# A graph and LSTM kernel on one Trainium2 core: other turns and banks at the LSTM's end, other orders around two batch norms, and x1 split for the last stage

## The chip, the cores and the metric

One core of one Trainium2 chip. The metric is the device time of one execution in microseconds (us). Engines: TensorE (PE, its weight loads PEld), VectorE (DVE), ScalarE (ACT), GpSimd (POOL), SyncE (SP, here only for DMAs).

## What is computed

x is [64 batches, 128 positions, 128 channels], adj is [128, 128].

```
h  = relu(adj @ relu(adj @ (x Wg0 + bg0)) Wg1 + bg1)
for p in 1..4:                        # LSTM over windows of p positions
    last = lstm(windows of h, p)      # gates i, f, g, o; h is updated
    h[last position of each window] = last
x1 = layernorm(x + h)                 # over 128 channels, per (batch, position)
A_hat = normalised adj + I
a   = A_hat @ x1
h1  = a W1.T + b1                     # 256 channels
hr  = relu(batchnorm(h1))             # statistics over all 64*128 rows
out = batchnorm(hr W2.T + b2)         # 128 channels, again over all rows
result = layernorm(x1 + out)
```

## The kernel before, in words

Data is held with channels (or positions) on the 128 partitions. The 64 batches make 16 groups of 4 (G = 16, GB = 4), a group is 128x512 numbers, one PSUM bank; groups go in 4 rounds of 4 (ITERS, Q). There are 8 banks. Each engine has its own program and runs it in order; the order between engines is made by semaphores, all written out by hand.

**LSTM.** Steps of the windows are laid in two slots, s = 0 (banks 0 to 3, one for each gate) and s = 1 (banks 4 to 7), of 25 steps each (SLOTS, STEPS); `turns()` (L97) gives the order in which steps of both slots alternate. A step (s, k) with j > 0 has on TensorE a first half of 12 products on the positions' inputs (three products for each of four gates, since each fp32 product is split in three single-pass ones, `split_products` L386), which waits only for the banks to be read, and a second half of 12 products on the state h of the step before of its slot. A step with j = 0 has 9 products and no second half. ScalarE reads the gates (L623), VectorE makes the cell (L945 to L952), ScalarE takes tanh (L684), VectorE makes h (L965) and splits it (L978, L980), or for the last step of a p = 4 window adds it to x (x_res, L976); `add_early` (L982, L986) adds the positions that p = 4 doesn't change.

While the p = 4 steps run (k from FIRST_P4 = 17), the first 8 groups of x + h are already transposed by TensorE (`to_nat` L459, 4 transposes of 128x128 into one bank, L461), copied out by ScalarE (`raw_group` L686) and measured by VectorE (`raw_stats` L1020). EARLY (L46) says in which step each is transposed and `early_bank` (L81) into which bank: bank c of the other slot, and the next step of that slot waits for the copy ahead of its first product (`early_before`, L477).

**Norms.** Layer norm 1 of round 0 has its root at L730 (ScalarE; a square root needs another function table than the gates), of round 1 at L733. `norm_round` interleaves per round on TensorE: transposes, aggregation (`aggregate` L503), first product (`first_product` L517); ScalarE copies (L693, L699) and VectorE takes statistics: `group_stats` (L1077) those of h1 for the first batch norm, `layer_norm` (L1082) those of rounds 2 and 3, with some groups' h1 statistics in between.

**Batch norm 1.** After all 32 statistics (L1071) both halves of 128 channels are aggregated (L1125) and their scale and shift worked out together in `bn_scalars` (L1102); ScalarE then makes hr (L774), TensorE the second product (L594), VectorE adds b2 into outT (L1130) and takes statistics of outT (L1133), group by group.

**Last stage.** After batch norm 2's scale and shift (L1118) the 16 groups of outT are normalised in place: groups 0 and 2 by VectorE (L1140), 1, 3, 4, 5 by ScalarE (L783), 6 to 15 by GpSimd (L376). TensorE adds x1 (an fp32 product with the identity, `add_x1` L578, L580) and outT times the centring matrix (L610) in one bank for each group: rounds 0 and 1 have their x1 laid ahead, rounds 2 and 3 get it when the bank's earlier group is scaled. VectorE takes statistics (L1150) and the factor (L1159 to L1178) for each unit of LAST_LN, six in all; ScalarE takes the roots (L790) and scales 14 of the groups (L797), VectorE two (L1185); SP writes each group out (L348).

Of the kernel before, what the change touches and what calls it, by code (L numbers as in the profile page):

```python
# [5 lines left out]
F32 = mybir.dt.float32  # L6
# [39 lines left out]
EARLY = {(1, FIRST_P4 + 4): (0, 1), (0, FIRST_P4 + 6): (2,), (1, FIRST_P4 + 5): (3,),  # L46
         (0, FIRST_P4 + 7): (4,), (1, FIRST_P4 + 6): (5,), (1, FIRST_P4 + 7): (6, 7)}
# [43 lines left out]
def early_before(s, k):  # L91

    last = EARLY.get(turn_before(s, k), ()) if (s, k) != (1, NSTEP - 1) else ()
    return max(last) + 1 if last else 0
# [26 lines left out]
def build(nc, xT_d, xs_d, mats_d, lw_d, vecs_d, out_d):  # L121
    ctx = ExitStack()
    with ctx:
# [45 lines left out]

        mats = sb("mats", [P, NMAT * P + 2 * HC * P])  # L170
# [58 lines left out]
        w2_read, st2_done = sem("w2_read"), sem("st2_done")  # L229
        centre_step = sem("centre_step")  # L230
# [56 lines left out]
        BN2_DVE, BN2_ACT = (0, 2), (1, 3, 4, 5)  # L287

        def bn2_ready(n):
            if n in BN2_DVE:  # L290
                return bn2_dve, BN2_DVE.index(n) + 1
            return (bn2_act, BN2_ACT.index(n) + 1) if n in BN2_ACT else (bn2_pool, n - 5)
# [59 lines left out]
        def _(pool):  # L352
# [20 lines left out]

            pool.wait_ge(bn_ready, 2)
            for n in range(6, G):
# [4 lines left out]
        def _(pe):  # L380
# [83 lines left out]
            def window_step(s, k):  # L464
# [123 lines left out]
            for r in range(ITERS):  # L588
                for q in range(Q):
                    if r:  # L590
                        pe.wait_ge(w2_read, (r - 1) * Q + q + 1)
                    for h in range(HC):
                        pe.wait_ge(hr_ready, r * (HC * Q) + (HC * q + h + 1))
                        last = nc.tensor.matmul(bank[q][:, :], w2T[:, h, :], hr[:, q, h, :],  # L594
                                                start=h == 0, stop=h == HC - 1)
# [20 lines left out]
        def _(act):  # L616
# [98 lines left out]
            for s, k in turns():  # L715
                window_gates(s, k)
                if (s, k) == (1, NSTEP - 2):
                    normalise(0, 1)
                elif (s, k) == (1, NSTEP - 1):
# [3 lines left out]
                if (s, k) == (1, NSTEP - 2):  # L723
# [520 lines left out]
```

## Time and profile before

| | us |
|---|---|
| three runs, median (lowest to highest) | 430.83 (429.93 to 431.45) |
| the profiled execution, its own time | 430.48 |
| its span, first to last instruction | 428.7 |
| TensorE busy | 412.4 (96%) |
| VectorE, ScalarE, GpSimd busy | 331.0, 294.2, 22.6 |
| mean granted TensorE clock | 0.997 of full speed |

An engine's idle time matters only where another engine waits for it, so the timeline of TensorE is read first, for its gaps and for what ended each. A line can be that of a helper. Matmuls are pipelined: their spacing, not their duration, is their cost. An fp32 product has two records (x8 for four products), an fp32r product one.

### The profile page before, as it was taken

The numbers are of one execution on the slowest core, as the hardware profiler recorded it, in microseconds if no ns is written. First come the engines' busy times: TensorE is split into PE (matmuls) and PEld (weight loads), VectorE is DVE, ScalarE is ACT, GpSimd is POOL, SyncE is SP. The second block draws the span as 40 slices with busy tenths as digits, with TensorE's granted clock in tenths as the row PEclk, the third lists the DMA queues.
The fourth block names the chain that finished last, engine by engine and source line by source line (L and its number), as shares of the span: only waits on it lengthen the run. The fifth ranks groups of instructions, "written<-read, shape, count | busy, mean of one in ns | idle before, by whom it ended". The sixth has DMA issues, their size and how long they took to land.

```text
span 428.7 us, 5730 instructions
## 1 busy us (share of the span) xinstructions
PE 412.4 (96%) x2082; PEld 328.9 (77%) x2082; DVE 331.0 (77%) x719; ACT 294.2 (69%) x534; POOL 22.6 (5%) x32
## 2 busy tenths in 40 slices
PE   9999999998999999999999999989999899899993
PEld 9999998986878888999998888868867555344762
DVE  5687768677787778778777788888699876688896
ACT  1466756686768767676767656666988988794376
POOL 2730000000000000000000000000000000000700
PEclk9999999999999999999999999999999999999998
DMA  8330300008100000000000000000000000000045
GB/s 296 136 99 1 99 2 0 2 0 341 52 0 2 1 1 2 0 2 0 0 2 0 2 1 0 2 1 0 2 0 2 2 0 2 0 0 0 2 167 224
DMA packets 5930, 15.44 MB, mean 36 GB/s; under 512 B 784, under 2 KB 1296, under 8 KB 5520
## 3 DMA queue, kind: packets, MB, share of 16 engines
q1 hardware_dynamic: 5616, 14.83, 9.3%
q8 instruction: 16, 0.26, 0.2%
q10 hardware_dynamic: 288, 0.26, 0.2%
q14 instruction: 10, 0.08, 0.1%
HBM read 10.90 MB, written 4.19 MB: 35 GB/s over the span
## 4 chain that ended last, share of the span: by engine, by line
PE 62%; DVE 23%; ACT 12%; issue 2%; DVEq 0%; ACTq 0%
PE bank L389 13%; PE bank L393 13%; PE bank L390 13%; PE bank L399 10%; PE bank L594 6%; PE bank L532 3%; ACT x L797 2%; DVE lnst L1150 2%; DVE x_res L986 2%; DVE hbuf L965 2%; ACT gg L684 1%; DVE cell L952 1%; DVE gi L950 1%; DVE st L1071 1%; PE bank L513 1%
## 5 line engine op out<-in xcount | busy, mean ns | idle before, releaser
L389 PE MATMUL bank<-h_hi,lw_lo 128*128 128x512 f32 (+1 forms) x182 | 70.9, 390 | 2.7 <-ACT x L688 1.6
L390 PE MATMUL bank<-h_hi,lw_hi 128*128 128x512 f32 (+1 forms) x182 | 70.8, 389 | 0.0
L393 PE MATMUL bank<-h_lo,lw_hi 128*128 128x512 f32 (+1 forms) x182 | 70.7, 388 | 0.0
L684 ACT ACTIVATE gg<-cell 128x512 f32<-128x512 f32 (+1 forms) x50 | 30.6, 613 | 53.5 <-DVE cell L952 39.8
L389 PE MATMUL bank<-hs_hi,lw_lo 128*128 128x512 f32 (+1 forms) x128 | 49.6, 388 | 1.1 <-DVE hs_hi L978 1.1
L623 ACT ACTIVATE gi<-bank,lbias 128x512 f32<-128x512 f32 (+1 forms) x66 | 44.0, 667 | 7.8 <-PE bank L393 6.3
L393 PE MATMUL bank<-hs_lo,lw_hi 128*128 128x512 f32 (+1 forms) x128 | 49.2, 385 | 0.0
L390 PE MATMUL bank<-hs_hi,lw_hi 128*128 128x512 f32 (+1 forms) x128 | 48.9, 382 | 0.0
L623 ACT ACTIVATE go<-bank,lbias 128x512 f32<-128x512 f32 (+1 forms) x66 | 44.6, 675 | 0.0
L623 ACT ACTIVATE gg<-bank,lbias 128x512 f32<-128x512 f32 (+1 forms) x66 | 44.3, 671 | 0.0
L389 PEld LDWEIGHTS bank<-h_hi,lw_lo 128*128 128x128 f32 x182 | 34.2, 188 | 10.5 <-ACT x L688 1.8
L393 PEld LDWEIGHTS bank<-h_lo,lw_hi 128*128 128x128 f32 x182 | 34.2, 188 | 6.9
L390 PEld LDWEIGHTS bank<-h_hi,lw_hi 128*128 128x128 f32 x182 | 34.2, 188 | 6.5
L965 DVE TENSOR_TENSOR hbuf<-go,gg 128x512 f32<-128x512 f32 (+1 forms) x36 | 24.0, 668 | 19.6 <-ACT gg L684 19.6
L399 PE MATMUL bank<-mats,ynat 128*128 128x128 f32 x256 | 30.5, 275 | 0.0
L399 PEld LDWEIGHTS bank<-mats,ynat 128*128 128x128 f32 x256 | 30.1, 192 | 0.6
L532 PE MATMUL bank<-aggT,mats 128*128 128x512 f32 x64 | 29.2, 597 | 0.5 <-ACT aggT L693 0.5
L594 PE MATMUL bank<-hr,mats 128*128 128x512 f32 x64 | 27.7, 594 | 1.5 <-ACT hr L774 1.5
L389 PEld LDWEIGHTS bank<-hs_hi,lw_lo 128*128 128x128 f32 x128 | 24.0, 188 | 6.0 <-DVE hs_hi L978 2.0
L393 PEld LDWEIGHTS bank<-hs_lo,lw_hi 128*128 128x128 f32 x128 | 24.0, 188 | 5.5 <-DVE hs_lo L980 1.2
L376 POOL TENSOR_SCALAR outT<-outT,bnsm 128x512 f32<-128x512 f32 x10 | 7.9, 805 | 373.8 <-DVE bnsm L1118 373.8
L623 ACT ACTIVATE gf<-bank,lbias 128x512 f32<-128x512 f32 (+1 forms) x32 | 21.1, 661 | 9.2 <-PE bank L393 8.5
(124 smaller groups left out, 772.0 us busy)
## 6 DMA issues: line engine op xcount, KB each, us to landing
x_res<-xs_dram SPq DMA_DIRECT2D x2, 2048.0 KB, 9.4
out_dram<-x SPq DMA_DIRECT2D x16, 256.0 KB, 2.0
xt_in<-xT_dram SPq DMA_DIRECT2D x15, 256.0 KB, 3.7
lw_raw<-lw_dram SPq DMA_DIRECT2D x1, 1536.0 KB, 8.4
mats<-mats_dram SPq DMA_DIRECT2D x1, 384.0 KB, 5.3
lw_raw<-lw_dram SPq DMA_DIRECT2D x1, 256.0 KB, 5.1
xt_in<-xT_dram ACTq DMA_DIRECT2D x1, 192.0 KB, 3.3
mats<-mats_dram SPq DMA_DIRECT2D x1, 192.0 KB, 3.0
```

Source lines behind the costliest of these rows:

```text
L389: nc.tensor.matmul(out, lw_lo[:, wk, cols], hi, start=start, stop=False)
L390: nc.tensor.matmul(out, lw_hi[:, wk, cols], hi, start=False, stop=False)
L393: return nc.tensor.matmul(out, lw_hi[:, wk, cols], lo, start=False, stop=stop)
L399: last = nc.tensor.matmul(bank[q][:, k * P:(k + 1) * P], data[:, q, k * P:(k + 1) * P], moving, start=True, stop=True)
L532: nc.tensor.matmul(w1_bank(r, q, h)[:, :], w1T[:, h, :], aggT[:, q, :], start=True, stop=True).then_inc(w1_done, 1)
L594: last = nc.tensor.matmul(bank[q][:, :], w2T[:, h, :], hr[:, q, h, :], start=h == 0, stop=h == HC - 1)
L623: nc.scalar.activation(out, src, ACT.Tanh if g == TANH_G else ACT.Sigmoid, bias=lbias[:, p - 1, g:g + 1]).then_inc(done, 1)
L684: nc.scalar.activation(gg[:, s, 0:n], cell[:, s, 0:n], ACT.Tanh).then_inc(w.tanh_ready, 1)
L797: last = nc.scalar.activation(x1[:, r * Q * GB + c, :], sum_bank(r, q)[:, k * P:(k + 1) * P], ACT.Copy, scale=lnsm[:, r % 2, 4, c:c + 1])
L965: V.tensor_tensor(h_places(s, k)[0], wb(go[:, s, :], p), wb(gg[:, s, :], p), ALU.mult).then_inc(w.h_full, 1)
L986: V.tensor_tensor(early(x_res, half, i), early(x_res, half, i), early(hT, half, i), ALU.add).then_inc(early_sum, 1)
L1150: ln2.then(V.bn_stats(lnst[:, r % 2, q * GB + k, :], sum_bank(r, q)[:, k * P:(k + 1) * P]))
```

## The change

1. **Turns and early groups.** `turns()` gives (1, 21) right behind (1, 20), and from k = 22 on the slots alternate, so that (0, 24) stands between (1, 23) and (1, 24). EARLY is laid anew; early groups take the banks from the top (3 - c of the other slot), so a step waits for their copies ahead of its last gates only; the transposes wait until the step before has that bank read. ScalarE's root of round 0 stands behind (0, 23), `normalise(0, 1)` behind (1, 23), `normalise(0, 2)` behind (0, 24); VectorE splits h at once in these steps.
2. **Statistics of h1** are taken later: two groups instead of four ahead of the end of round 2's layer norm, then group 2, and two instead of two in round 3's; the rest behind.
3. **Batch norm 1** goes half by half; hr of round 0 is made half by half too, and the second products follow that order.
4. **Batch norm 2's statistics** are taken from the bank, ahead of adding b2; the last group's b2 is added by ScalarE, and b2 enters the shift.
5. **Last stage.** GpSimd splits x1 of groups 8 to 15 into two fp32r parts while the second products run, and TensorE adds it with two single-pass products. Of outT, VectorE normalises group 0 in four pieces and group 2, ScalarE 1, 3 to 7, 14, 15, GpSimd 8 to 13. VectorE takes some groups' statistics ahead of `last_factor`, and ScalarE's last root stands ahead of `scale_group(4, 1)`.

```diff
@@ -43,8 +43,8 @@
-EARLY = {(1, FIRST_P4 + 4): (0, 1), (0, FIRST_P4 + 6): (2,), (1, FIRST_P4 + 5): (3,),
-         (0, FIRST_P4 + 7): (4,), (1, FIRST_P4 + 6): (5,), (1, FIRST_P4 + 7): (6, 7)}
+EARLY = {(0, FIRST_P4 + 5): (0,), (1, FIRST_P4 + 5): (1, 2), (0, FIRST_P4 + 6): (3,),
+         (1, FIRST_P4 + 6): (4,), (0, FIRST_P4 + 7): (5,), (1, FIRST_P4 + 7): (6, 7)}
@@ -78,31 +78,28 @@
-def early_bank(s, k, c):
-    return 1 + c if (s, k) == (1, NSTEP - 1) else 4 * (1 - s) + c
-def turn_before(s, k):
-    return (1, k - 2) if s == 0 else (0, min(k + 1, NSTEP - 1))
...
-        if k < FIRST_P4 - 1:
+        if k < FIRST_P4 - 1 or k > FIRST_P4 + 4:
...
-    yield 1, NSTEP - 1
+        if k == FIRST_P4 + 4:
+            yield 1, k
+TURNS = tuple(turns())
+def turn_before(s, k):
+    return TURNS[TURNS.index((s, k)) - 1]
+def early_bank(s, c):
+    return 4 * (1 - s) + 3 - c
@@ -371,8 +374,20 @@
+            for q in range(Q):
+                pool.wait_ge(*x1_ready(ITERS - 1, q))
             pool.wait_ge(bn_ready, 2)
-            for n in range(6, G):
+            nc.gpsimd.tensor_copy(ident_r[:, :], ident[:, :]).then_inc(ident_r_ready, 1)
+            for c in range(G // 2):
+                own = x1[:, batches(G // 2 + c), :].rearrange("p b d -> p (b d)")
+                nc.gpsimd.tensor_copy(x1_hi[:, c, :], own).then_inc(x1_hi_ready, 1)
+                pool.wait_ge(x1_hi_ready, c + 1)
+                nc.gpsimd.tensor_tensor(x1_lo[:, c, :], own, x1_hi[:, c, :].bitcast(F32),
+                                        ALU.subtract).then_inc(x1_split, 1)
+            pool.wait_ge(bn_ready, 3)
+            for n in BN2_POOL:
@@ -474,12 +489,13 @@
-                if early_before(s, k):
-                    pe.wait_ge(raw_out, early_before(s, k))
+                laid = EARLY.get(turn_before(s, k), ()) if k else ()
...
+                    if 3 - c < len(laid):
+                        pe.wait_ge(raw_out, laid[3 - c] + 1)
@@ -487,9 +503,8 @@
-                    pe.wait_ge(win[of].gate_read, min(gates_before(of, ko) + early_bank(s, k, c) % 4 + 1,
-                                                      gates_before(of, ko + 1)))
-                    to_nat(n, early_bank(s, k, c))
+                    pe.wait_ge(win[of].gate_read, gates_before(of, ko) if n == 0 else gates_before(of, ko) + 4 - c)
+                    to_nat(n, early_bank(s, c))
@@ -497,13 +512,14 @@
-            for s, k in turns():
+            for s, k in TURNS:
...
-                    pe.wait_ge(raw_out, min(EARLY_ROUNDS * Q, 6 + q))
+                    if q >= 2:
+                        pe.wait_ge(raw_out, 7 if q == 3 else 8)
@@ -585,28 +601,48 @@
...
+            for h in range(HC):
                 for q in range(Q):
+                    pe.wait_ge(hr_ready, h * Q + q + 1)
+                    last = second_product(q, h)
+                    if h == HC - 1:
+                        last.then_inc(w2_done, 1)
...
-                pe.wait_ge(w2_read, G - Q + q + 1)
+                if q < Q - 1:
+                    pe.wait_ge(w2_read, G - Q + q + 1)
+                else:
+                    pe.wait_ge(w2_last, 1)
                 add_x1(1, q)
+            def add_x1_parts(r, q):
+                c = (r - 2) * Q + q
+                pe.wait_ge(x1_split, c + 1)
+                nc.tensor.matmul(sum_bank(r, q)[:, :], ident_r[:, :], x1_hi[:, c, :], start=True, stop=False)
+                nc.tensor.matmul(sum_bank(r, q)[:, :], ident_r[:, :], x1_lo[:, c, :], start=False, stop=False)
             pe.wait_ge(centre_step, 2)
+            pe.wait_ge(ident_r_ready, 1)
...
-                        add_x1(r, q)
+                        add_x1_parts(r, q)
                     n = r * Q + q
-                    pe.wait_ge(*bn2_ready(n))
+                    if n:
+                        pe.wait_ge(*bn2_ready(n))
                     for k in range(GB):
+                        if n == 0:
+                            pe.wait_ge(bn2_dve, k + 1)
@@ -712,23 +748,22 @@
-            for s, k in turns():
+            for s, k in TURNS:
                 window_gates(s, k)
-                if (s, k) == (1, NSTEP - 2):
-                    normalise(0, 1)
-                elif (s, k) == (1, NSTEP - 1):
+                if (s, k) == (1, NSTEP - 1):
...
-                if (s, k) == (1, NSTEP - 2):
+                for step in EARLY:
+                    if turn_before(*step) == (s, k):
+                        for c, n in enumerate(EARLY[step]):
+                            raw_group(n, early_bank(step[0], c))
+                if (s, k) == (0, FIRST_P4 + 6):
+                    ln_root(0, ln_var, ln_sd)
+                elif (s, k) == (1, FIRST_P4 + 6):
+                    normalise(0, 1)
+                elif (s, k) == (0, FIRST_P4 + 7):
                     normalise(0, 2)
...
@@ -763,23 +798,33 @@
...
+            bn_root(1, 0)
+            bn_root(2, 1)
+            for h in range(HC):
+                act.wait_ge(bn_ready, h + 1)
                 for q in range(Q):
...
+            act.wait_ge(st2_done, G)
+            nc.scalar.activation(outT[:, grp(G - 1)], bank[Q - 1][:, :], ACT.Identity,
+                                 bias=vecs[:, V_B2:V_B2 + 1]).then_inc(w2_last, 1)
+            bn_root(3, 2)
+            act.wait_ge(bn_ready, 3)
+            def second_norm(n):
@@ -798,12 +843,17 @@
+            for n in (1, 3, 4, 5, 6):
+                second_norm(n)
             last_root(0)
+            second_norm(7)
...
+            second_norm(14)
...
+            second_norm(15)
@@ -812,8 +862,8 @@
+            last_root(5)
             scale_group(4, 1)
-            last_root(5)
@@ -1040,31 +1090,28 @@
-                    left = None
                 step_full(s, k)
-                if j == p - 1 and (s, k) not in ((1, FIRST_P4 + 3), (1, NSTEP - 1)):
-                    left = left or (s, k)
-                else:
-                    if left:
-                        step_parts(*left)
+                left = (s, k) if j == p - 1 and k <= FIRST_P4 + 3 and (s, k) != (1, FIRST_P4 + 3) else None
+                if not left:
...
-                if (s, k) == (0, FIRST_P4 + 5):
-                    raw_stats(0, 1)
-                elif (s, k) == (1, FIRST_P4 + 4):
-                    raw_stats(2)
-                elif (s, k) == (0, FIRST_P4 + 6):
+                if (s, k) == (1, FIRST_P4 + 4):
+                    raw_stats(0)
+                elif (s, k) == (0, FIRST_P4 + 5):
+                    raw_stats(1, 2)
+                elif (s, k) == (1, FIRST_P4 + 5):
...
-                elif (s, k) == (1, FIRST_P4 + 5):
+                elif (s, k) == (0, FIRST_P4 + 6):
...
+                    raw_stats(5)
+                elif (s, k) == (0, FIRST_P4 + 7):
                     normalise(0, 0)
-                    raw_stats(5)
@@ -1084,61 +1131,75 @@
-                    if q < 2:
+                    if q < len(behind):
...
-            group_stats(0, 1)
-            layer_norm(2, (2, 3))
-            group_stats(4)
-            layer_norm(3, (5, 6))
-            group_stats(*range(7, G))
+            group_stats(0)
+            layer_norm(2, (1,))
+            group_stats(2)
+            layer_norm(3, (3, 4))
+            group_stats(*range(5, G - 1))
...
+            w1_stats(G - 1, 0)
+            first_aggregate(0)
+            bn_variance(0, None, 1)
+            w1_stats(G - 1, 1)
+            bn_factors(0, vecs[:, V_G1:V_G1 + 1], vecs[:, V_BE1:V_BE1 + 1], 1)
+            first_aggregate(1)
+            bn_variance(1, None, 2)
+            bn_factors(1, vecs[:, V_G1 + 1:V_G1 + 2], vecs[:, V_BE1 + 1:V_BE1 + 2], 2)
...
+                V.bn_stats(st2[:, g, :], bank[g % Q][:, :]).then_inc(st2_done, 1)
+                if g < G - 1:
+                    V.tensor_scalar(outT[:, grp(g)], bank[g % Q][:, :], vecs[:, V_B2:V_B2 + 1], None,
+                                    ALU.add).then_inc(w2_read, 1)
...
+            for k in range(GB):
+                second_norm(slice(k * P, (k + 1) * P))
+            second_norm(grp(2))
@@ -1196,15 +1257,18 @@
+            last_stats(3, 0)
             last_factor(2)
-            last_stats(3, 0, 1, 2, 3)
+            last_stats(3, 1, 2, 3)
             last_variance(3)
+            last_stats(4, 0)
...
-            last_stats(4, 0, 1)
+            last_stats(4, 1)
             last_variance(4)
+            last_stats(5, 2)
             last_factor(4)
-            last_stats(5, 2, 3)
+            last_stats(5, 3)
```

## Rows read from the trace of the kernel before

**Rows 1.** Timeline of TensorE: start us, us, engine, line; idle before it, and its releaser.
```profile
272.01 0.40 PE L389 MATMUL bank<-h_hi,lw_lo 128*128 128x512 f32 x1
...
274.88 0.39 PE L389 MATMUL bank<-hs_hi,lw_lo 128*128 128x512 f32 x1
...
279.75 1.05 PE L461 MATMUL bank<-ident,x_res 128*128 128x128 f32 x8
282.44 0.51 PE L389 MATMUL bank<-h_hi,lw_lo 128*128 128x512 f32 x1 [1.64 <-ACT x L688]
...
311.71 0.50 PE L389 MATMUL bank<-hs_hi,lw_lo 128*128 128x512 f32 x1 [0.99 <-DVE hs_hi L978]
...
316.62 3.66 PE L532 MATMUL bank<-aggT,mats 128*128 128x512 f32 x8
...
335.62 0.71 PE L461 MATMUL bank<-ident,x_res 128*128 128x128 f32 x4 [1.29 <-DVE x L1028]
...
368.12 27.73 PE L594 MATMUL bank<-hr,mats 128*128 128x512 f32 x64 [1.50 <-ACT hr L774]
395.69 3.60 PE L580 MATMUL bank<-x,ident 128*128 128x512 f32 x8
400.07 7.38 PE L610 MATMUL bank<-centre,outT 128*128 128x128 f32 x64 [0.79 <-DVE outT L1140]
```

**Rows 2.** Timeline of VectorE from the LSTM's end to the first batch norm.
```profile
277.26 0.69 DVE L976 TENSOR_TENSOR x_res<-x_res,hbuf 128x512 f32<-128x512 f32 x1
...
324.03 2.47 DVE L1071 BATCH_NORM_STATS2 st<-h 128x6 f32<-128x512 f32 x4
...
364.68 1.03 DVE L1125 BATCH_NORM_AGGREGATE mv<-st 128x2 f32<-128x96 f32 x2
```

**Rows 3.** Timeline of ScalarE in the LSTM's last steps and at the first batch norm.
```profile
297.24 0.63 ACT L684 ACTIVATE gg<-cell 128x512 f32<-128x512 f32 x1 [1.69 <-DVE cell L952]
...
298.78 1.28 ACT L704 ACT_TABLE_LOAD   x1
...
302.19 0.68 ACT L623 ACTIVATE gi<-bank,lbias 128x512 f32<-128x512 f32 x1
...
310.29 1.65 ACT L710 ACTIVATE x<-x,lnsm 128x128 f32<-128x128 f32 x4
...
367.25 19.86 ACT L774 ACTIVATE hr<-h,bnsm 128x512 f32<-128x512 f32 x28 [1.10 <-DVE bnsm L1118]
```

**Rows 4.** Timeline of VectorE from the last second product on.
```profile
395.89 0.75 DVE L1130 TENSOR_SCALAR outT<-bank,vecs 128x512 f32<-128x512 f32 x1 [0.24 <-PE bank L594]
396.68 0.69 DVE L1133 BATCH_NORM_STATS2 st<-outT 128x6 f32<-128x512 f32 x1
...
401.24 1.78 DVE L1150 BATCH_NORM_STATS2 lnst<-bank 128x6 f32<-128x128 f32 x8 [0.48 <-PE bank L610]
403.06 0.61 DVE L1159 SCALAR_TENSOR_TENSOR lnsm<-lnst 128x8 f32<-128x8 f32 x1
...
407.49 0.17 DVE L1159 SCALAR_TENSOR_TENSOR lnsm<-lnst 128x8 f32<-128x8 f32 x1
...
413.19 3.25 DVE L1150 BATCH_NORM_STATS2 lnst<-bank 128x6 f32<-128x128 f32 x16
```

**Rows 5.** L1140 and L376 by source: durations ns min/median/max, first and last start us.
```profile
L1140 DVE TENSOR_SCALAR outT<-outT,bnsm x2: 546/734/921, 399.4 to 399.8; 128x512 f32<-128x512 f32 x2
...
L376 POOL TENSOR_SCALAR outT<-outT,bnsm x10: 758/762/1036, 399.4 to 406.6; 128x512 f32<-128x512 f32 x10
```

**Rows 6.** Timeline of ScalarE in the last stage.
```profile
413.30 4.23 ACT L797 ACTIVATE x<-bank,lnsm 128x128 f32<-128x128 f32 x16 [0.66 <-DVE lnsm L1178]
...
424.85 1.14 ACT L797 ACTIVATE x<-bank,lnsm 128x128 f32<-128x128 f32 x4 [0.57 <-DVE lnsm L1178]
```

**Rows 7.** Timeline of GpSimd and of VectorE while GpSimd splits the LSTM's weights.
```profile
23.17 1.78 POOL L364 TENSOR_TENSOR lw_lo<-lw_raw,lw_hi 128x512 fp32r<-128x512 f32 x1
...
23.72 0.68 DVE L900 SCALAR_TENSOR_TENSOR g_lo<-bank,g_hi 128x512 fp32r<-128x512 f32 x1
```

More of the change, by code:

```diff
@@ L168, in build @@
         outT = at("outT", 96, [P, G * NT])
+        x1_hi = at("x1_hi", 144, [P, G // 2, NT], F32R)
+        x1_lo = at("x1_lo", 160, [P, G // 2, NT], F32R)
+        ident_r = at("ident_r", 176, [P, P], F32R)
         mats = sb("mats", [P, NMAT * P + 2 * HC * P])
@@ L1033, in _ @@
             left = None
-            for s, k in turns():
+            for s, k in TURNS:
                 p, _, _, j = STEPS[s][k]
@@ L1092, in layer_norm, with bn_variance @@
                 normalise(r, 0)
-            group_stats(0, 1)
-            layer_norm(2, (2, 3))
-            group_stats(4)
-            layer_norm(3, (5, 6))
-            group_stats(*range(7, G))
+            group_stats(0)
[3 more added lines that the diff above has]
+            group_stats(*range(5, G - 1))
             bst = Steps(dve, bn_step)
-            def bn_scalars(c0, n, g0, be0, count):
-                v, sd, r, t, neg = (bnsm[:, k, c0:c0 + n] for k in range(5))
-                scale = bnsm[:, 6, c0:c0 + n]
-                mean, var = mv[:, c0:c0 + n, 0], mv[:, c0:c0 + n, 1]
+            def bn_variance(c, shift, count):
+                mean, var = mv[:, c, 0:1], mv[:, c, 1:2]
@@ L1107, in bn_scalars @@
                 bst.settle()
-                V.tensor_scalar(v, var, EPS, None, ALU.add).then_inc(bn_var, 1)
-                bst.then(V.tensor_scalar(neg, mean, -1.0, None, ALU.mult))
+                V.tensor_scalar(bnsm[:, 0, c:c + 1], var, EPS, None, ALU.add).then_inc(bn_var, 1)
+                if shift is None:
+                    bst.then(V.tensor_scalar(bnsm[:, 4, c:c + 1], mean, -1.0, None, ALU.mult))
+                else:
+                    bst.then(V.tensor_scalar(bnsm[:, 4, c:c + 1], mean, -1.0, shift, ALU.mult, ALU.subtract))
@@ L1110, in bn_scalars, with bn_factors @@
                 dve.wait_ge(bn_var, count)
-                inverse(bst, v, t)
+                inverse(bst, bnsm[:, 0, c:c + 1], bnsm[:, 3, c:c + 1])
+            def bn_factors(c, gamma, beta, count):
+                v, sd, r, t, neg, _, scale, shift = (bnsm[:, k, c:c + 1] for k in range(8))
                 dve.wait_ge(bn_sd, count)
                 root_inverse(bst, sd, r, t)
-                bst.then(V.tensor_tensor(scale, r, vecs[:, g0:g0 + n], ALU.mult))
+                bst.then(V.tensor_tensor(scale, r, gamma, ALU.mult))
@@ L1115, in bn_scalars @@
                 bst.settle()
-                for c in range(n):
-                    shift, beta = bnsm[:, 7, c0 + c:c0 + c + 1], vecs[:, be0 + c:be0 + c + 1]
-                    last = V.scalar_tensor_tensor(out=shift, in0=bnsm[:, 6, c0 + c:c0 + c + 1],
-                                                  scalar=bnsm[:, 4, c0 + c:c0 + c + 1], in1=beta,
-                                                  op0=ALU.mult, op1=ALU.add)
-                last.then_inc(bn_ready, 1)
-            dve.wait_ge(st1_done, HC * G)
@@ L1124, in _, with first_aggregate @@
-            for h in range(HC):
-                bst.then(V.bn_aggr(mv[:, h, :], st1[:, h, :, :].rearrange("p a s -> p (a s)")))
-            bn_scalars(0, HC, V_G1, V_BE1, 1)
+                V.scalar_tensor_tensor(out=shift, in0=scale, scalar=neg, in1=beta, op0=ALU.mult,
+                                       op1=ALU.add).then_inc(bn_ready, 1)
+            def first_aggregate(h):
+                dve.wait_ge(st1_done, HC * (G - 1) + h + 1)
+                bst.then(V.bn_aggr(mv[:, h, :], st1[:, h, :, :].rearrange("p a s -> p (a s)")))
@@ L1128, in _ @@
+            w1_stats(G - 1, 0)
[6 more added lines that the diff above has]
+            bn_factors(1, vecs[:, V_G1 + 1:V_G1 + 2], vecs[:, V_BE1 + 1:V_BE1 + 2], 2)
             for g in range(G):
                 dve.wait_ge(w2_done, g + 1)
-                V.tensor_scalar(outT[:, grp(g)], bank[g % Q][:, :], vecs[:, V_B2:V_B2 + 1], None,
-                                ALU.add).then_inc(w2_read, 1)
@@ L1138, in _, with second_norm @@
-            dve.wait_ge(bn_ready, 2)
-            for n in BN2_DVE:
-                V.tensor_scalar(outT[:, grp(n)], outT[:, grp(n)], bnsm[:, 6, 2:3], bnsm[:, 7, 2:3],
+            bn_variance(2, vecs[:, V_B2:V_B2 + 1], 3)
+            bn_factors(2, vecs[:, V_G2:V_G2 + 1], vecs[:, V_BE2:V_BE2 + 1], 3)
+            dve.wait_ge(bn_ready, 3)
+            def second_norm(own):
+                V.tensor_scalar(outT[:, own], outT[:, own], bnsm[:, 6, 2:3], bnsm[:, 7, 2:3],
                                 ALU.mult, ALU.add).then_inc(bn2_dve, 1)
+            for k in range(GB):
+                second_norm(slice(k * P, (k + 1) * P))
```

61 lines of the change are left out of this document (24 added, 37 removed).

## The prediction

> **What bounds the kernel now.** I read the timeline of TensorE first. Its products follow each other closely for nearly the whole span, so I looked for its gaps: 1.64 and 0.99 us in the LSTM's last steps, 1.29 at 335.62, 1.50 ahead of the second products (368.12) and 0.79 ahead of the last stage (400.07) [rows 1]. Up to 400 a microsecond is won only where one of these closes. Then the timeline of VectorE behind 400: it takes the statistics of the last stage without a gap, 16 of them in 3.25 us [rows 4], and ScalarE behind it is full as well, 16 scalings in 4.23 us [rows 6]. There VectorE and ScalarE set the end, not TensorE. All sums are against the profiled execution (430.48 us, span 428.7), which lies 0.35 under the median of the runs, 430.83; I add the 0.35 at the end.
>
> **Turns and early groups.** Products of a first half come every 0.239 us: 12 from 272.01 to 274.88 [rows 1]. Now (1, 21)'s nine and (0, 22)'s twelve stand one behind the other there, with the second half of (0, 22) moved behind: 272.01 + 21 x 0.239 = 277.0. Then come the transposes of group 0, which need the x_res add of (1, 20). That one keeps its place in VectorE's order: 277.26 + 0.69 = 277.95 [rows 2]. So TensorE waits 1.0, transposes (0.4: 8 take 1.05 in the row with their tail), does the second half (2.8), and is at 281.2 where before it was at 282.44 [rows 1]. One group is transposed later than before, 0.4; the gain so far is 0.85, of the 1.64. Both copies into the first banks were the cause of the 1.64, and with the top banks that cause is gone; what is late next is that add.
>
> The next thing late is ScalarE's root with a table load on either side. Behind (0, 23) it has tanh, which VectorE's cell holds near 297.2 [rows 3], a copy, two loads of 1.28, the root, then four gates of (1, 23) 0.57 apart, the last 0.69 long: 297.2 + 0.5 + 0.6 + 2.8 + 1.7 + 0.7 = 303.5. Group 5's transposes now wait for the last of these gates, as its bank is the fourth one (before: the first). TensorE is there after 281.2 + 6.5 + 2 x 6.1 + 2.9 = 302.8 (steps with two, one, one early groups, and a first half). It waits 0.7. I take the load's price from its row; the wait can be 0 if tanh comes earlier and 1.5 if VectorE, which now splits h at once and takes statistics, holds it longer.
>
> From 303.5: transposes and second half of (0, 24) 3.2, first half of (1, 24) 2.9, two groups 0.9, so (1, 24)'s second half starts at 310.5 with h long made. Before it started at 311.71. But the first aggregate must be copied by ScalarE behind (0, 24)'s tanh (about 310.3), two copies 1.1, a normalisation in four pieces 1.6 [rows 3], four gates 2.4 and the copy 0.6. That is 316.4; the first product stood at 316.62 [rows 1]. The two gaps close and a new wait of about 1.3 opens in front of that product. **Gain 0.2**; VectorE's statistics of groups 6 and 7 come at the same time as before. Bounds: 2.6 (both gaps gone, nothing new) and -1.2.
>
> **Statistics of h1 later.** TensorE waits 1.29 at 335.62 for VectorE's normalised x1 [rows 1], the end of a VectorE stretch without gaps from 316 on. Four statistics of h1 took 2.47 with their tail, 0.60 each [rows 2]; ahead of that point now stand four instead of eight, 2.4 less. The wait goes whole: **gain 1.3**. What is late next is TensorE itself. The moved statistics are covered by VectorE's idle time behind 351, where it waits for ScalarE's h1 ahead of each. If they were not done in time, batch norm 1 would begin up to 2.4 later.
>
> **Batch norm 1.** Before: last statistic, both aggregates 1.03 (364.68) [rows 2], one set of scalars, hr at 367.25, first product 368.12. Now half 0 is aggregated one statistic earlier, but ScalarE's program has the roots of both halves ahead of its first hr, and the second root waits for VectorE's half 1: aggregate 0 at 363.8, its variance 364.4 to 364.6, last statistic to 365.4, factor 0.86 (an estimate: five small steps that wait for each other, of about 0.17 each, as the one of rows 4), aggregate 0.56, variance 0.17, root 0.2: hr at 367.05. **Gain 0.2**, not the 1.0 that an hr at half 0's factor would give. The second products of half 0 (0.43 x 2 each, from 27.73 for 64) outlast the factor of half 1, so nothing waits there.
>
> **Batch norm 2.** With statistics straight from the bank the b2 addition leaves the chain behind the last product: 396.68 - 395.89 = **0.8 gained** [rows 4]. The last group's addition goes to ScalarE, 0.6, beside VectorE's aggregate, and the last x1 product waits for it: it would start at 397.9, the copy is there at 397. Free.
>
> GpSimd's splitting (8 pairs, an estimate of 1.9 each: the subtraction's 1.78, which holds a wait of some 0.5, and a copy of 0.6) runs from 368 to 384 beside the second products. VectorE's two operations in each 1.72 us period now need 1.3.
>
> SP's program and its 16 output transfers are untouched; they follow the scalings.
>
> **Last stage.** Against its start: VectorE's two in-place operations and GpSimd's block each other. Alone GpSimd's takes 0.76, the first took 1.036; VectorE's took 546 ns and then 921 [rows 5], the second ending just behind GpSimd's first. Small scalar_tensor_tensor operations wait too: 0.61 at 403.06, 0.17 once GpSimd is done [rows 4]. Now VectorE has five such operations, so piece 1 ends at 399.65, pieces 2 to 4 each behind one of GpSimd's, at 400.4, 401.1, 401.9, group 2 at 402.9; statistics start at 402.8 instead of 401.24, 1.6 later. But GpSimd, with six groups instead of ten, is done at 404.3, ahead of the small operations, which lost 0.44 + 0.46 + 0.19 + 0.52 = 1.6 between 403 and 406.7. The first factor comes out at 406.5, before 406.66; ready for the second 0.15 earlier too. The rows show the two taking turns; whether they always do, two operations of VectorE can't say (rival E). The Trainium skill, page "SBUF — State Buffer", section "SBUF: two separate sides", has the port pair of the two engines held exclusively for a whole instruction by whichever starts first, with no turns promised: by that alone the pieces could stand behind all of GpSimd's groups and the sum would be 0.6 instead of 2.4.
>
> TensorE's 16 records of x1 products become single-pass ones: 0.86 (3.60 for 8 records, with the tail) against 2 x 0.235 each, 0.39 x 8 = 3.1 us of TensorE. VectorE took the statistics without a gap behind it, so this is worth nothing on the path. The reordering puts 0.8 of statistics ahead of factors 2, 3 and 4: the factor of round 1 comes 0.55 later, ScalarE's ten remaining scalings of a group (1.0 each) [rows 6] start at 413.84 instead of 413.30, and earlier last roots give back 0.5. ScalarE: 413.84 + 4.0 + 0.9 + 3.0 + 0.8 + 1.0 + 0.4 + 2.0 + 0.1 = 426.05; before 424.85 + 1.14 = 425.99. **Loss 0.1.**
>
> **Sum:** 0.2 + 1.3 + 0.2 + 0.8 - 0.1 = 2.4. 430.48 - 2.4 = 428.1, and with the 0.35 **428.4 us**.
>
> **Rivals.**
> A. The LSTM's end closes for good: VectorE's x_res add and ScalarE's tanh come early enough, the 2.6 of both gaps are gained, 2.4 more: 426.0. For it: VectorE has slack in most steps. Against: the add's own time in the trace. 0.20.
> B. The last steps get worse: the table loads and the wait for the fourth bank add up, VectorE falls behind by immediate splits; 1.4 lost on my 0.2: 429.8. 0.16.
> C. TensorE bounds the last stage after all and its 3.1 us come out: 425.3. Against: VectorE's statistics without gaps. 0.08.
> D. Slower: GpSimd's splitting holds VectorE beside the second products. Place: the 9 periods from 368 to 384. VectorE's slack there is 1.72 - 1.30 = 0.42 in a period; if each b2 addition waited a whole subtraction (1.3), a period would be 2.6, 0.86 x 9 = 7.7 lost: 436.1. It decides from 0.42 of waiting per period, and from 0.69 the total is slower than before. Against: an operation with a bank as source took 0.68 within GpSimd's subtraction [rows 7], and bank statistics kept their pace in the last stage. 0.04.
> E. No turns in the last stage: GpSimd's six groups go ahead of pieces 2 to 4, 399.5 + 6 x 0.76 + 0.6 = 404.6, statistics 1.8 later than I take: 430.2. Against: the 921 ns operation got in behind one of GpSimd's. 0.04.
> The forecast has the rest, 0.48.
>
> **Numbers.** The range 426.0 to 429.8 takes in A and B and leaves out C, D and E, 0.16. About 0.3% (1.3 us) is what a measurement of this kernel can tell from no change: faster means under 429.5. The forecast, A and C lie there, 0.76, and of B a small part: 0.79. Same takes the rest of B and E: 0.16. Slower is D and a little of B: 0.05.
>
> **What would show it.** In the changed kernel's timeline of TensorE: a wait of about 1.0 ahead of the first early transposes, one below 1 ahead of group 5's, a wait ahead of the first W1 product; no gap near 335; second products starting some 1.7 earlier; the scale of batch norm 2 some 2.5 earlier. VectorE's pieces of group 0 would stand 0.75 apart, TensorE would have gaps in the last stage, and the time from batch norm 2's shift to the end would be as before within 0.5. I am wrong if that stretch shrinks by a microsecond or more, if the second products run slower than 0.86 each, or if the first W1 product moves by more than 1.

## The result and the profile after

The changed kernel takes 426.72 us (median of 4 runs, 426.56 to 427.69) against 430.86 (4 runs, 429.93 to 431.45) for the kernel before, beside it: ratio 0.9915, interval [0.9892, 0.9937]. So the kernel is faster, clear of the spread of the runs, by just under one per cent. The forecast was 428.4, range 426.0 to 429.8: the median lies in the range, 1.7 below the forecast. The profiled execution took 426.75 (span 424.9).

TensorE's timeline after, from the step where the programs begin to differ; lines between stand for others that start without idle time:

```profile
271.44 0.40 PE L404 MATMUL bank<-h_hi,lw_lo 128*128 128x512 f32 x1
...
277.64 0.68 PE L476 MATMUL bank<-ident,x_res 128*128 128x128 f32 x4 [1.05 <-DVE x_res L1026]
...
303.12 0.71 PE L476 MATMUL bank<-ident,x_res 128*128 128x128 f32 x4 [0.56 <-ACT go L659]
...
315.80 3.70 PE L548 MATMUL bank<-aggT,mats 128*128 128x512 f32 x8 [0.68 <-ACT aggT L729]
...
350.04 1.98 PE L548 MATMUL bank<-aggT,mats 128*128 128x512 f32 x4 [0.48 <-ACT aggT L729]
...
365.49 27.73 PE L605 MATMUL bank<-hr,mats 128*128 128x512 f32 x64 [1.20 <-ACT hr L806]
393.06 3.60 PE L596 MATMUL bank<-x,ident 128*128 128x512 f32 x8
396.50 8.06 PE L646 MATMUL bank<-centre,outT 128*128 128x128 f32 x64
...
411.12 0.50 PE L630 MATMUL bank<-x_hi,ident_r 128*128 128x512 f32 x1 [1.16 <-ACT x L842]
```

Against [rows 1] the gaps 1.64, 0.99, 1.29 and 0.79 are gone; 1.05, 0.56 and 0.68 are new, and 1.16 in the last stage. The forecast had the first three new ones as 1.0, 0.7 and 1.3.

VectorE around the second batch norm's shift, after, from its last statistics of outT on (the five operations at 395.97 are the four pieces of group 0 and group 2 whole):

```profile
393.26 0.70 DVE L1185 BATCH_NORM_STATS2 st<-bank 128x6 f32<-128x512 f32 x1 [0.37 <-PE bank L605]
...
395.72 0.22 DVE L1167 SCALAR_TENSOR_TENSOR bnsm<-bnsm,vecs 128x1 f32<-128x1 f32 x1
395.97 2.24 DVE L1197 TENSOR_SCALAR outT<-outT,bnsm 128x128 f32<-128x128 f32 x5
398.34 1.78 DVE L1211 BATCH_NORM_STATS2 lnst<-bank 128x6 f32<-128x128 f32 x8
400.16 0.17 DVE L1220 SCALAR_TENSOR_TENSOR lnsm<-lnst 128x8 f32<-128x8 f32 x1
400.25 0.17 DVE L1221 TENSOR_TENSOR lnsm<-lnst 128x8 f32<-128x8 f32 x1
400.45 0.55 DVE L1223 SCALAR_TENSOR_TENSOR lnsm<-lnsm 128x8 f32<-128x8 f32 x1
...
402.22 0.12 DVE L1237 SCALAR_TENSOR_TENSOR lnsm<-lnsm 128x8 f32<-128x8 f32 x1
402.37 0.17 DVE L1239 SCALAR_TENSOR_TENSOR lnsm<-lnsm 128x8 f32<-128x8 f32 x1
```

The shift is ready at 395.94 (before 399.34), the statistics start 2.40 behind it (before 1.90), and the first factor ends 6.60 behind it. Before it ended 7.32 behind, at 406.66. Three of the small operations that lead to it, in the kernel before:

```profile
403.78 0.63 DVE L1162 SCALAR_TENSOR_TENSOR lnsm<-lnsm 128x8 f32<-128x8 f32 x1
...
405.62 0.31 DVE L1176 SCALAR_TENSOR_TENSOR lnsm<-lnsm 128x8 f32<-128x8 f32 x1
405.96 0.69 DVE L1178 SCALAR_TENSOR_TENSOR lnsm<-lnsm 128x8 f32<-128x8 f32 x1
```

The first scalings of the last stage, by ScalarE, before and then after:

```profile
406.69 2.17 ACT L797 ACTIVATE x<-bank,lnsm 128x128 f32<-128x128 f32 x8 [2.04 <-DVE lnsm L1178]
```

```profile
402.57 2.17 ACT L842 ACTIVATE x<-bank,lnsm 128x128 f32<-128x128 f32 x8 [0.62 <-DVE lnsm L1239]
```

I cut each profiled execution at four places: the first product of a half step at 271.44 (272.01 before), the first W1 product, the first second product, the end of the shift.

| stretch, us | before | after | gain | forecast |
|---|---|---|---|---|
| start to the half step | 272.01 | 271.44 | 0.57 | 0 |
| to the first W1 product (LSTM's end) | 44.61 | 44.36 | 0.25 | 0.2 |
| to the second products (h1's statistics, batch norm 1) | 51.50 | 49.69 | 1.81 | 1.5 |
| to the shift (batch norm 2) | 31.22 | 30.45 | 0.77 | 0.8 |
| to the end (last stage) | 29.31 | 29.00 | 0.31 | -0.1 |

Ahead of the half step both programs are the same. Without that first row the change gives 3.14, and the forecast was 2.4. So 0.74 has to be explained, and the 0.57.

### The profile page after: what moved, and what is told of

It reads as the page before. It is cut to its first block, busy times and chain, and to the rows that moved or that the text cites. A ratio compares the mean times of both kernels' runs of the same rounds, so it can differ in the third digit from the quotient of the medians.

```text
span 424.9 us, 5771 instructions
## 1 busy us (share of the span) xinstructions
PE 408.4 (96%) x2082; PEld 327.9 (77%) x2082; DVE 328.0 (77%) x728; ACT 296.4 (70%) x540; POOL 34.3 (8%) x45
## 4 chain that ended last, share of the span: by engine, by line
PE 61%; DVE 21%; ACT 13%; issue 2%; DMA 1%; DVEq 0%; ACTq 0%
PE bank L404 12%; PE bank L408 12%; PE bank L405 12%; PE bank L414 10%; PE bank L605 7%; PE bank L548 6%; PE bank L529 3%; ACT x L842 2%; ACT gg L720 2%; DVE lnst L1211 2%; DVE hbuf L1015 2%; DVE cell L1002 2%; DVE x_res L1036 2%; DVE gi L1000 2%; ACT x L746 1%
```

## The experiments

The medians of one and the same kernel differ by 0.4 (the changed kernel: 426.72 and 427.15), so what a part is worth is read from the stretches of the table; these repeat within 0.06 in every kernel that has the same program there.

Four kernels ran beside the kernel before at 430.49 (429.96 to 431.12).

**The statistics of h1 alone**, in the kernel before:

```
-group_stats(0, 1); layer_norm(2, (2, 3)); group_stats(4); layer_norm(3, (5, 6)); group_stats(*range(7, G))
+group_stats(0);    layer_norm(2, (1,));   group_stats(2); layer_norm(3, (3, 4)); group_stats(*range(5, G))
```

> The kernel before with only the statistics of h1 moved later (four instead of eight ahead of batch normalised group of round 2, the rest behind the last W1 products). Theory P (the prediction): the wait of 1.29 us of TensorE at 335.62 goes whole and nothing takes its place: 1.3 faster than before, 429.5; the first transposes of round 3 start at about 334.3, the second products at 366.8. Rival T (the changed kernel's trace, where the same place is reached 1.4 earlier against the first W1 product and 1.5 by the next wait at 350): the piece is worth 1.5, 429.3. Rival Z: the statistics come out at the end as a later batch norm 1, 0 to 0.3 faster.

429.11 us, ratio 0.9962 [0.9950, 0.9974]. First W1 product to second products: 49.95 instead of 51.50, so 1.55, and the other stretches are unchanged. TensorE's timeline in it at that place:

```profile
330.61 3.60 PE L532 MATMUL bank<-aggT,mats 128*128 128x512 f32 x8
...
334.05 0.61 PE L461 MATMUL bank<-ident,x_res 128*128 128x128 f32 x4
```

The transposes no longer wait and start 0.16 ahead of the modelled end of the product before them (334.21); behind the wait, four of them took 0.71 [rows 1], here 0.61. So the wait listed as 1.29 was worth 1.29 + 0.16 + 0.10 = 1.55. The two small terms are read from the lines, not tested apart. Theory T holds; P had the mechanism and was 0.25 short. The changed kernel has another 0.25 in this stretch (49.69), the gain of batch norm 1.

**The LSTM's end as before**, in the changed kernel (EARLY, turns, the banks, and the order in which ScalarE and VectorE issue there).

```
-for s, k in TURNS:      # k > FIRST_P4 + 4: (1, k) right behind (0, k)
+for s, k in turns():    # (1, k - 1) behind (0, k) to the end
```

> The changed kernel with the LSTM's end as before (turns, early groups, their banks and the order of ScalarE and VectorE there), all else kept. Theory P: this part is worth 0.2 us, so 426.9 against 426.7. Rival A of the prediction, in part: it is worth what the start of its first W1 product shows, 0.82 earlier in the changed kernel's trace, 427.5. Rival N (nothing): the 0.57 by which the two traces differ ahead of 268 us, where both programs are the same, is variation between executions, and in this kernel's own trace the same point lies anywhere between. The first W1 product, counted from the second half of (1, 20) ahead of it, tells: 0.25 later than in the changed kernel by P, 0.8 by A.

427.55 us, ratio 0.9937 [0.9919, 0.9954]. Its half step starts at 272.65, its first W1 product at 317.29: 44.64, against 44.36 with the change. The part is worth 0.25 to 0.3, P. The later stretches are those of the changed kernel (49.65, 30.45, 29.00).

**x1 not split.** GpSimd's loop of `tensor_copy` and `subtract` is left out, and

```
-add_x1_parts(r, q)
+add_x1(r, q)
```

> The changed kernel without the splitting of x1: the last stage adds x1 of rounds 2 and 3 in one product of full precision each, as before (two passes' records of 0.43 us each on TensorE instead of two single ones of 0.23), and GpSimd's 17 operations beside the second products are gone. Theory P: TensorE is not what bounds the last stage, 0 to 0.4 us slower than the changed kernel: 426.7 to 427.1, and the second products keep their 0.86 each. Rival C of the prediction: TensorE's 3.1 us are what the last stage lives on, 429 to 430. Rival D: GpSimd's splitting held VectorE beside the second products; without it these come earlier and the kernel is faster than 426.4.

427.12 us, ratio 0.9925 [0.9912, 0.9938]. Its last stage takes 29.12 instead of 29.00: splitting x1 is worth 0.12. TensorE's period for a group is 1.75 us in it (the centring products at 406.13, 407.88, 409.63) and 1.35 in the changed kernel, 0.40 x 8 = 3.2 us less of TensorE's time, and 0.12 of it reaches the end. Rival C falls. The stretch of the second products is 30.45 with GpSimd's 17 operations beside it and without them: rival D falls.

**Group 0 in one piece.**

```
-for k in range(GB): second_norm(slice(k * P, (k + 1) * P))
+second_norm(grp(0))
```

> The changed kernel with group 0 of batch norm 2 normalised by VectorE in one operation, as before, instead of four. In the changed kernel's trace the four take 1.79 us from start to end (0.346, 0.723, 0.334 and 0.632) and the first statistics come 2.40 after the shift; the one operation took 0.546 before, and the first statistics came 1.90 after the shift. Theory L (the pieces lose): statistics 0.5 earlier and the end 0.4 to 0.5 earlier, 426.2 to 426.3. Theory S (the pieces let TensorE start earlier, and something else sets the statistics): no change or 0.2 slower.

427.86 us, ratio 0.9934 [0.9923, 0.9946]; last stage 29.02 (29.00). Theory L falls, though its first half came true. VectorE in it, the shift being ready at 396.26:

```profile
396.29 1.39 DVE L1194 TENSOR_SCALAR outT<-outT,bnsm 128x512 f32<-128x512 f32 x2
398.15 1.78 DVE L1207 BATCH_NORM_STATS2 lnst<-bank 128x6 f32<-128x128 f32 x8 [0.48 <-PE bank L643]
399.97 0.60 DVE L1216 SCALAR_TENSOR_TENSOR lnsm<-lnst 128x8 f32<-128x8 f32 x1
400.50 0.16 DVE L1217 TENSOR_TENSOR lnsm<-lnst 128x8 f32<-128x8 f32 x1
400.70 0.62 DVE L1219 SCALAR_TENSOR_TENSOR lnsm<-lnsm 128x8 f32<-128x8 f32 x1
...
402.69 0.17 DVE L1235 SCALAR_TENSOR_TENSOR lnsm<-lnsm 128x8 f32<-128x8 f32 x1
```

GpSimd's last three groups there:

```profile
399.05 2.26 POOL L391 TENSOR_SCALAR outT<-outT,bnsm 128x512 f32<-128x512 f32 x3
```

The statistics start 1.90 behind the shift, 0.5 earlier, and two small operations now take 0.60 and 0.62 where one took 0.55 and one 0.17: the factor ends 6.60 behind the shift again. In both kernels GpSimd's last group ends 5.05 behind the shift (399.05 + 2.26 = 401.31 here), and the second long operation ends at 401.32. So a new theory: with six groups this end sets the factor, from whichever point the statistics started.

The next four ran beside the kernel before at 430.42 (429.69 to 431.62).

**Four groups for GpSimd** (one piece kept).

```
-BN2_ACT, BN2_POOL = (1, 3, 4, 5, 6, 7, 14, 15), tuple(range(8, 14))
+BN2_ACT, BN2_POOL = (1, 3, 4, 5, 6, 8, 7, 9, 14, 15), tuple(range(10, 14))
```

> The kernel with group 0 in one piece, and in it GpSimd normalises four groups of batch norm 2 instead of six (groups 8 and 9 go to ScalarE, 8 ahead of its first root and 9 behind it). Theory G (what sets the first factor is when GpSimd is done, since its in-place operations hold VectorE's small ones: with six groups the factor stood 6.60 us after the shift with one piece and with four pieces alike, GpSimd ending 5.1 after the shift both times): GpSimd ends 3.6 after the shift, the two small operations that took 0.61 and 0.63 take 0.17 each, and the factor comes at 5.7 after the shift; of these 0.9, 0.6 to 0.9 reach the end: about 426.0. Rival H (the small operations are long for another reason, such as their place right behind the statistics): factor still at 6.6, no gain, 426.9; ScalarE's two more groups could then cost 0.2.

426.02 us, ratio 0.9897 [0.9880, 0.9914]. The last stage takes 28.16, 0.86 less than with six groups. GpSimd's end is 3.57 behind the shift. VectorE in it, shift at 396.00:

```profile
397.89 1.78 DVE L1208 BATCH_NORM_STATS2 lnst<-bank 128x6 f32<-128x128 f32 x8 [0.47 <-PE bank L643]
399.71 0.17 DVE L1217 SCALAR_TENSOR_TENSOR lnsm<-lnst 128x8 f32<-128x8 f32 x1
399.80 0.17 DVE L1218 TENSOR_TENSOR lnsm<-lnst 128x8 f32<-128x8 f32 x1
400.00 0.17 DVE L1220 SCALAR_TENSOR_TENSOR lnsm<-lnsm 128x8 f32<-128x8 f32 x1
...
401.54 0.17 DVE L1236 SCALAR_TENSOR_TENSOR lnsm<-lnsm 128x8 f32<-128x8 f32 x1
```

GpSimd is done before the first small operation starts, both are short, and the factor ends at 401.71, 5.71 behind the shift: G, to the digit. With nothing held, the factor ends 3.82 behind the start of the statistics (5.71 - 1.89).

**Group 8's statistics behind the factor of round 1.**

```
-last_stats(3, 0); last_factor(2); last_stats(3, 1, 2, 3)
+last_factor(2); last_stats(3, 0, 1, 2, 3)
```

> The changed kernel with VectorE's statistics of the last stage's group 8 (four, 0.8 us) behind the factor of round 1 again, as before, instead of ahead of it. Theory F (the prediction's term): they put the factor 0.5 later than its root allows; behind it, ScalarE's sixteen scalings of round 1 start 0.5 earlier than the 1.40 us of idle time that they have ahead of them now, and the end comes 0.3 to 0.5 earlier, near 426.3. Rival V (VectorE's own total sets the end): the statistics fill the time in which VectorE waits for the root, without them it stands idle, its later factors come as much later, and the end is the same or up to 0.4 later.

426.97 us, ratio 0.9920 [0.9906, 0.9935]; last stage 28.75, 0.25 less, which the medians don't show. ScalarE's scalings of round 1 in the changed kernel, and then in this one:

```profile
409.93 4.23 ACT L842 ACTIVATE x<-bank,lnsm 128x128 f32<-128x128 f32 x16 [1.40 <-DVE lnsm L1239]
413.93 0.33 ACT L835 ACTIVATE lnsm<-lnsm 128x16 f32<-128x16 f32 x1
414.82 3.20 ACT L842 ACTIVATE x<-bank,lnsm 128x128 f32<-128x128 f32 x12 [0.56 <-DVE lnsm L1239]
```

```profile
409.63 4.24 ACT L842 ACTIVATE x<-bank,lnsm 128x128 f32<-128x128 f32 x16 [0.67 <-DVE lnsm L1239]
413.64 0.33 ACT L835 ACTIVATE lnsm<-lnsm 128x16 f32<-128x16 f32 x1
414.98 3.21 ACT L842 ACTIVATE x<-bank,lnsm 128x128 f32<-128x128 f32 x12 [1.01 <-DVE lnsm L1239]
```

The idle time ahead of round 1 falls by 0.73, and 0.45 comes back ahead of the next round (0.56 to 1.01), where VectorE is late. F was right about the place (0.73, I had said 0.5), but only 0.25 reaches the end, just under F's 0.3 to 0.5; that a part of it comes back is V's mechanism.

**The second root behind the first hr.**

```
-bn_root(2, 1)                      # ahead of the loop over hr
+if (h, q) == (0, 0): bn_root(2, 1) # behind the first second_in
```

> The changed kernel with ScalarE's root of batch norm 1's half 1 behind its first activation of hr instead of ahead of it. In the changed kernel's trace the factor of half 0 is there at 363.81, and the first hr starts at 364.64, right behind the root of half 1. Theory R (the second root holds the first hr): hr starts 0.8 earlier, the second products 0.8 earlier (their wait falls from 1.20 to 0.4), and the end 0.8 earlier, near 426.0. Rival Q: the activations then run into each other with VectorE's small steps of half 1, its factor comes later than the fourth hr, and TensorE waits ahead of half 1's products: gain 0 to 0.3.

426.04 us, ratio 0.9903 [0.9887, 0.9919]. The first W1 product to the second products takes 48.92, 0.78 less, and nothing later moves. ScalarE after, then in this kernel:

```profile
364.53 0.20 ACT L803 ACTIVATE bnsm<-bnsm 128x1 f32<-128x1 f32 x1 [2.03 <-DVE bnsm L1153]
364.64 19.84 ACT L806 ACTIVATE hr<-h,bnsm 128x512 f32<-128x512 f32 x28
```

```profile
363.89 0.81 ACT L806 ACTIVATE hr<-h,bnsm 128x512 f32<-128x512 f32 x1 [1.35 <-DVE bnsm L1168]
364.61 0.19 ACT L803 ACTIVATE bnsm<-bnsm 128x1 f32<-128x1 f32 x1
```

R holds: the prediction's 0.2 instead of 1.0 for batch norm 1 was this root.

**The normalisation of group 2 later.**

```
-elif (s, k) == (0, FIRST_P4 + 7): normalise(0, 2)
+if (s, k) == (1, NSTEP - 1): normalise(0, 2)   # behind agg_out(0, 0), agg_out(0, 1) and the tanh
```

> The changed kernel with ScalarE's normalisation of group 2 of round 0 (four pieces, 1.64 us from 311.32 to 312.96) moved from behind (0, 24) to behind both copies of the aggregates and the last tanh. Theory M: these pieces are why the first W1 product waits 0.68: its aggregate is copied at 314.1 instead of 315.13, the wait is gone (an aggregate's products are in the way until 315.1), and 0.7 is kept to the end, near 426.0. Rival N: the normalisation, the table load and the root behind it come 1.4 later, and so do VectorE's normalised groups of round 1; TensorE waits there and gains nothing, or loses.

426.81 us, ratio 0.9917 [0.9902, 0.9931]: nothing. TensorE in it:

```profile
315.00 3.66 PE L548 MATMUL bank<-aggT,mats 128*128 128x512 f32 x8
321.07 1.12 PE L548 MATMUL bank<-aggT,mats 128*128 128x512 f32 x2 [0.62 <-ACT aggT L729]
```

Counted from the half step the first W1 product comes 0.86 earlier (43.51 for 44.37), the second products only 0.06 (94.00 for 94.06): the third group's W1 product waits 0.62, for an aggregate that ScalarE copies behind a table load, the root and two copies of h1. N, one place earlier than I had it.

Three kernels last, beside the kernel before at 429.96 (429.81 to 431.05).

**The changed kernel again**, without an edit.

> The changed kernel once more. If the 0.57 us by which its first trace was ahead of the kernel before at 268 us, where both programs are the same, belongs to the program, then its median stays near 426.7 and that point near 268.7; if it is variation between executions (the same point came 0.3 to 1.3 later in the four kernels that are the changed one up to there), single times spread from 426.5 to 427.8, and from TensorE's first W1 product to the end the trace takes 109.1 us again, within 0.05.

427.15 us (426.80 to 428.45), ratio 0.9936 [0.9924, 0.9948]. The half step starts at 271.86 and the last three stretches are 49.70, 30.44 and 29.00, as in the first trace.

**The three gains together.**

> The changed kernel with the three edits that gained when made alone: ScalarE's second root behind the first hr (0.78 between the first W1 product and the second products), group 0 in one piece with four groups for GpSimd (0.84 behind the shift), group 8's statistics behind the factor of round 1 (0.25). Theory A (they lie in a row on one path): the sum, 1.87, so from the first W1 product to the end 107.3 instead of 109.14, and a median near 424.9. Rival B (the last two take from the same idle time of ScalarE): 1.6 to 1.7, near 425.1.

425.17 us, ratio 0.9891 [0.9875, 0.9908]; the three stretches are 48.94, 30.45 and 27.87, together 107.25 instead of 109.14. The gains add: 0.78 + 0.84 + 0.25 = 1.87. A. It is faster than both kernels: 1.9 by the stretches and 2.0 by the medians against the changed one.

**The same with ScalarE's copies in another order.**

```
-w1_out(0, 0); agg_out(0, 2); w1_out(0, 1); agg_out(0, 3)
+agg_out(0, 2); w1_out(0, 0); agg_out(0, 3); w1_out(0, 1)
```

> The kernel of the three edits, with ScalarE's normalisation of group 2 moved as in the run that lost its 0.80 again at the third W1 group, and there the copies of the third and fourth aggregates ahead of the copies of h1 that stood in front of them. Theory C (only the order of ScalarE's copies gave it back): the first W1 product 0.8 earlier, the third group's no longer waits, the fourth's waits up to 0.5: 0.3 to 0.8 faster than without, 424.2 to 424.6. Rival T (ScalarE's total bounds this stretch: it is busy without a gap from 316 to 329): TensorE waits in another place, 0 to 0.2 gained, 424.8.

425.14 us, ratio 0.9888 [0.9875, 0.9900]. Its first W1 product is 0.86 earlier (43.54 behind the half step for 44.40), then TensorE waits in two other places:

```profile
322.68 1.96 PE L548 MATMUL bank<-aggT,mats 128*128 128x512 f32 x4 [0.33 <-ACT h L732]
...
328.52 1.72 PE L529 MATMUL bank<-ahatT,x 128*128 128x128 f32 x13 [0.33 <-ACT x L743]
```

To the second products it takes 50.05 where the kernel without takes 48.94: 1.11 later against the 0.86 of the start, so it loses 0.25, which the medians don't tell. C falls, and so does T's gain. ScalarE is busy without a gap from 319.7 to 329.4 here; that an earlier copy makes a later one late is argued from this, and which of the two waits costs the 0.25 stays open.

## Why the prediction was right, and where it was not

**LSTM's end.** Forecast 0.2, measured 0.25 in the traces and 0.25 to 0.3 with the part undone. The waits came where forecast: 1.05 for the x_res add (1.0), 0.56 ahead of group 5 (0.7), and one ahead of the first W1 product. That one is listed as 0.68 where I had 1.3: TensorE's work ahead of it ended at 315.12 + 0.57 = 315.7 on the clock of before, and I had 315.1. The product itself stands at 315.80 + 0.57 = 316.4, as forecast, though the terms that the text adds up for it give 316.0; tanh's own time, about 0.5, is missing among them. Rivals A and B fall.

**Statistics of h1.** The mechanism was right and its size off: the term of 1.3 measured 1.55. I took the listed gap for the price of the wait. It counts from the modelled end of a product whose successor could have started 0.16 earlier, and the first transposes behind it came 0.10 slower. The Trainium skill, page "Perfetto Trace Analysis", section "Tensor Engine Instruction (MATMUL, LD_WEIGHTS)", says that this end is estimated, not observed; the trace agrees, with starts 0.16 ahead of it.

**Batch norm 1.** 0.2 forecast, 0.25 measured (49.95 with the statistics of h1 alone, 49.70 with all), and the reason that it is not more, the second root ahead of the first hr, is shown by its opposite: 0.78 more without it.

**Batch norm 2.** 0.8 forecast, 0.77 measured. No run undid this part by itself; the rows show it: from the first operation behind the last second product to the shift it took 399.34 - 395.89 = 3.45 before [rows 4] and 395.94 - 393.26 = 2.68 after. GpSimd's subtraction took 1.27 (I had 1.3), and it cost VectorE nothing.

**Last stage.** Forecast a loss of 0.1, measured a gain of 0.31; this is the step that failed. Two terms make up the time of the first factor, which I had 0.16 earlier and which came 0.72 earlier.

- The start of the statistics. The text had it 1.6 later, as pieces of group 0 would stand 0.75 apart, each behind one of GpSimd's groups. They took 0.35, 0.72, 0.33 and 0.63: two got in for each of GpSimd's, and the statistics were 0.5 later.
- The small operations. They lost 0.44 + 0.46 + 0.19 + 0.52 = 1.6 before, and I took all of it as gained. With six groups GpSimd is still busy when the third one starts: it takes 0.55 instead of 0.17 and ends with GpSimd's last group (5.06 and 5.05 behind the shift). So 0.38 stays and 1.23 is gained.

0.50 - 1.23 is the 0.72, but for rounding. The first term is the one that counted. With statistics 1.6 later nothing would have been held, and the factor would have come 3.46 + 3.82 = 7.3 behind the shift, an estimate from the trace before and the one with four groups; I had 7.2. `one_piece` shows the other side: statistics 0.5 earlier bring nothing while GpSimd's six groups end at 5.05. What brings something is a smaller share for GpSimd (factor at 5.71 with four groups).

Behind the first factor the sum was nearer. From the first scaling to the scalings of round 1 it takes 7.36, before 6.61: 0.75 more, where I had 0.7; 0.73 of it goes when group 8's statistics stand behind the factor. From there to the end it takes 15.01, before 15.35: 0.34 less, where I had 0.5 from earlier last roots. No run undid these roots alone. With group 8's statistics behind, this stretch takes 15.49, and with x1 not split 15.14, so both have a part in the 0.34. The time behind the shift shrank by 0.31, within the 0.5 that the text allowed.

The Trainium skill, page "SBUF — State Buffer", section "SBUF: two separate sides", has the shared port pair held for a whole instruction. The trace agrees for operations of VectorE that read two inputs from SBUF: in `one_piece` two 128x8 scalar_tensor_tensor, 0.17 each when GpSimd is done, took 0.60 and 0.62 and ended at 400.57 and 401.32, where its groups ended (401.31, and 0.75 earlier). Two such operations of the changed kernel that start at 400.16 and 400.25, just as GpSimd's last group does (400.17), took 0.17 each, and that group 0.81 instead of 0.76. By its exclusive hold alone all pieces could have stood behind GpSimd's groups; that did not happen (rival E).

**What is left.** With 3.14 the change stands at a ratio of 0.9927, inside both intervals (around 0.9915 and 0.9936). The medians of the first comparison are 4.1 apart, those of the second 2.8, so about 1.0 of the 4.1 is taken as not the program's; 0.57 of it is seen in the profiled pair. That the first median came out closer to rival A's 426.0 than to the forecast is therefore chance in part, and A's mechanism did not happen: the LSTM's end gained 0.25, not 2.6. The forecast lacked 0.74: 0.25 for h1's statistics, 0.05 each for the LSTM's end and batch norm 1, 0.4 for the last stage.

## What to carry to other kernels

Where GpSimd and VectorE both work in place on one tensor, choose GpSimd's share by when it ends, not by how much it takes off: with six groups its end, not the start of VectorE's statistics, set the next small chain. Read the order of one engine's program as part of the chain too: a root placed one line too early cost 0.78, as much as a whole operation taken from the chain. And cut two traces at places where both programs are the same before a difference of 1 us is explained: here 0.57 of it lay ahead of the first edit.

## What the runs showed of the hardware

Programs that are the same to 271 us reach that point at different times: 271.44 and 271.86 for the same kernel, up to 272.65 for one with a later edit. With x1 not split it is 272.30, and those 0.86 are there at 7 us already, in TensorE's first products. The windows from 5 to 7 us of the changed kernel and of that one; columns: stretch and its length, busy time of TensorE (and its products), of its weight loads, VectorE, ScalarE and GpSimd, granted clock, DMA share, GB/s.

```profile
5.00:7.00 2.00, 1.98 (x17) 1.98 (x18) 1.86 (x9) 0.20 (x1) 0.00 (x0) 1.00 0.99 300
```

```profile
5.00:7.00 2.00, 1.97 (x9) 1.97 (x10) 1.78 (x9) 0.20 (x1) 0.00 (x0) 1.00 1.00 339
```

17 products in two microseconds against 9 (0.112 us apart in the one, 0.213 in the other), at a granted clock of 1.00, the level of 2.4 GHz, in both records. What decides it no run here shows.

VectorE's operations with a bank as source kept their pace beside GpSimd: statistics every 0.198 us in the last stage, and 0.69 and 0.73 for the two operations of each second product, the same beside GpSimd's splitting and without it.
